# A ten-stage model on one core: the last stores are waited for by one engine, and runs of unread TensorE products get other lengths

## The chip, the core and the metric

The kernel runs on one core of a Trainium2 chip. The core has five engines that run side by side and meet by semaphores: TensorE (PE in the profile; its weight loads are PEld), VectorE (DVE), ScalarE (ACT), GpSimd (POOL) and SyncE (SP), which only issues transfers. An engine's queue is named with a q (ACTq). Sixteen DMA engines move data between the device memory and the on-chip memory. TensorE's clock has two levels, 1.2 and 2.4 GHz; the profile calls the granted clock 0.50 and 1.00. The metric is the time of one execution on the device in microseconds (us), lower is better.

## The reference

A batch of 16 images of 3 x 96 x 96 and 16 texts of 32 tokens becomes h, 16 x 69 tokens of width 256, and passes four layers, each an attention-like part and a feed-forward part, every part on a normalised copy and added back:

```
h = concat(patch_embedding(image), text_encoder(tokens))      # 16 x 69 x 256
h = h + selective_scan(norm(h));   h = h + two_group_mixture(norm(h))
h = h + sparse_attention(norm(h)); h = h + ternary_mlp(norm(h))
h = h + sign_attention(norm(h));   h = h + dequantised_mlp(norm(h))
h = h + top32_attention(norm(h));  h = h + sigmoid_mixture(norm(h))
```

The change touches the mixture of the first layer and the top-32 attention of the last. In the mixture each of the 1104 tokens is routed, in each of two groups, to the best two of 32 experts:

```
scores = softmax(x @ router)                    # 1104 x 32, twice
weight, expert = top_k(scores, 2)
ys = (silu(x[tok] @ wg) * (x[tok] @ wu)) @ wd   # rows sorted by expert
out[tok] += ys * weight
```

In the last attention each of 16 heads keeps, for each query, only the 32 largest of the causal scores before the softmax.

## The kernel before

The program is a row of stages. Each is opened by `stage` (L87 and on) as a block in which every engine has its own list of instructions; at its end each engine runs a closing instruction (DRAIN, line L94 in the profile), tells GpSimd, and GpSimd releases all of them into the next stage. The semaphores of a stage are used again two stages later, after a clearing by GpSimd; a few with fixed numbers live through the whole program (`y_cleared`, `pairs_landed`, `gathered`, `fetched`).

`keep_warm(nc, m, bank, products)` (L184, its product is L188) issues that many products of 128 x 128 by 128 x 512 in bfloat16 into a bank of the product memory that nothing reads. They stand in TensorE's list like any other work.

`mixture0` is made of these stages, in this order:

- `layernorm`, then `route` (L1233): TensorE makes the router's logits, ScalarE and VectorE choose the experts; with `sigmoid` false TensorE ends with 88 unread products.
- `dispatch` (L1370), called placing in this text: VectorE works out for each of the 12 tiles of 92 tokens the block of 128 rows and the place in it that each (token, expert) pair gets. Then, per tile t, VectorE makes `block_hot` (L1522) and `place_hot` (L1525), ScalarE `token_hot` (L1450), and TensorE multiplies them into one bank (L1432); there are two buffers of each. VectorE reads the bank at L1527. In front of the first of these products stand the expert table's transpose (L1425) and 34 unread products.
- `run_blocks` (L1547): about 76 blocks of 128 rows in rounds of four. GpSimd gathers a block's rows (L1623), SyncE fetches the expert's weights (L1612, L1614) when the buffer's last user is done, TensorE turns the rows (L1640), multiplies (L1650, L1658), VectorE and ScalarE work between, and ScalarE issues the store of the block's result from its own queue (L1679), with `stored[r]` telling of its landing. TensorE starts with 24 unread products. GpSimd ends by waiting for `stored` of all four buffers (L1631).
- `combine` (L1732), called collecting: GpSimd gathers, for 9 tiles of 128 tokens, the four stored rows of each token (36 gathers, L1760, a ring of 16 buffers that lies partly where `run_blocks` had its results); VectorE weighs and adds them (`weigh`, L1792, L1794); TensorE turns each sum (`turn_sum`, L1894) and VectorE adds it to h (`add_sum`, L1801). In between, by tile, the three compute engines prepare the next feed-forward part's ternary weights (`weights_beside`; on TensorE `turn_up` after tiles 3 and 4, L1873 and L1874, and `turn_down` after tiles 5 and 6, L1883). The next stage is attention 1's layer norm, whose first products are L241.

`attend_top` (L2177) is the last attention. Over 16 batches, shifted against one another by `staged`, TensorE makes the scores of batch b + 3, turns the weights of batch b and makes the output of batch b - 1; VectorE finds the top 32 (`mark`), GpSimd spreads queries (L2233), subtracts and divides, and ScalarE copies scores, takes exp (L2373) and copies the turned weights (L2384, L2388), in one queue. `turn(b)` runs unread products while batch b + 4's scores are awaited or were just taken: 40 for batch 0, 7 for later ones.

```python
            def scores(b):
                bank = SCORES + b % 2
                pe.wait_ge(q_out_ready, b + 1)
```

Of the kernel before, what the change touches and what calls it, by code (L numbers as in the profile page):

```python
# [537 lines left out]
def setup(nc, m, d):  # L538
# [13 lines left out]
    m.pairs = nc.dram_tensor("pairs", (N, 8), F32).ap()  # L552
    m.pairs_landed = nc.alloc_semaphore("pairs_landed", num=GATHER_SEM + 59)
# [679 lines left out]
def route(nc, m, groups, experts, w, sigmoid, meanwhile=None):  # L1233
# [15 lines left out]
    with stage(nc, "logits_ready", "logits_taken", "exp_ready", "route_step", "parts_ready", "turned",  # L1249
# [5 lines left out]
        def _(pe):  # L1255
# [9 lines left out]
            if not sigmoid:  # L1265
                keep_warm(nc, m, 4, 88)
                return
# [102 lines left out]
def dispatch(nc, m, d):  # L1370
# [29 lines left out]
    with stage(nc, "both_ready", "sums_ready", "step", "slots_known", "place_ready", "block_ready",  # L1400
# [6 lines left out]
        def _(pe):  # L1407
# [19 lines left out]
            keep_warm(nc, m, 6, 34)  # L1427
# [119 lines left out]
def run_blocks(nc, m, d, blocks):  # L1547
# [16 lines left out]
    def value(i, r, more=0):  # L1564
        return i * ROUND + (r + more)
# [23 lines left out]
    with stage(nc, "weights_0", "weights_1", "weights_2", "weights_3", "downs_0", "downs_1", "downs_2", "downs_3",  # L1589
# [27 lines left out]
        @block.gpsimd  # L1617
        def _(pool):
            def gather(i, r):
                wait(pool, idled, i, r, 0)  # L1620
                wait(pool, index_ready, i, r, 1)
                nc.gpsimd.tensor_tensor(m.idle, m.idle, m.idle, ALU.add).then_inc(idled, 1)  # L1622
                pool.indirect_dma_start(xr[r], None, x_rows, bass.IndirectOffsetOnAxis(ap=idx[r], axis=0),  # L1623
                                        bounds_check=N - 1, oob_is_err=False).then_inc(gathered[r], 16)

            def step(i, r, until=2 * ROUND):
                if r + ROUND < until:
                    gather(*shifted_by(i, r, ROUND))
            last = all_rounds(pool, step, ROUND)
            for r in range(ROUND):  # L1630
                pool.wait_ge(stored[r], last * 16 + 16)  # L1631
# [42 lines left out]
        def _(act):  # L1674
            def store(n, r):
                at = n * P if isinstance(n, int) else act.snap(n * P)
                act.wait_ge(y_ready, n + 1)
                act.wait_ge(m.y_cleared, 16)
                act.dma_start(y_rows[bass.ds(at, P), :], y[r]).then_inc(stored[r], 16)  # L1679

            def step(i, r, until=2 * ROUND):
# [8 lines left out]
                if not isinstance(n, int) or n >= 0:  # L1690
                    store(n, (r - 1) % ROUND)
# [7 lines left out]
            store(value(last, 0, ROUND - 1), ROUND - 1)  # L1699
# [32 lines left out]
def combine(nc, m, blocks):  # L1732
# [16 lines left out]
    with stage(nc, "weighed", "sum_turned", "sum_taken", "step", "inverse_ready", "divided", "summed", "scaled",  # L1749
# [5 lines left out]
        def _(pool):  # L1755
            for n in range(4 * NWIDE_T):
# [110 lines left out]
        def _(pe):  # L1867
# [19 lines left out]
            def turn_sum(t):  # L1887
                n = token_rows(t)
                pe.wait_ge(weighed, 4 * (t + 1))
# [287 lines left out]
def attend_top(nc, m, v_bias):  # L2177
# [39 lines left out]
    with stage(nc, "cleared", "q_half_ready", "room_cleared", "mask_ready", "q_out_ready", "v_out_ready", "scores_ready", "scores_taken",  # L2217
# [77 lines left out]
        def _(pe):  # L2295
            def scores(b):
                bank = SCORES + b % 2
                pe.wait_ge(q_out_ready, b + 1)
# [18 lines left out]
            def turn(b):  # L2317
                if b >= 1:
                    pe.wait_ge(turned_taken, b)
                if has(b + 3):  # L2320
                    pe.wait_ge(scores_taken, b + 4)
                    keep_warm(nc, m, LAST_T, 7 if b else 40)
# [685 lines left out]
```

## Time and profile before

| | |
|---|---|
| median of 3 runs | 1571.03 us (1569.22 to 1571.53) |
| profiled execution: time, span | 1570.81 us, 1569.0 us |
| mean granted clock of TensorE | 0.951 |
| TensorE busy | 1357.6 us, 87% of the span |
| VectorE busy | 818.8 us, 52% |
| ScalarE busy | 598.1 us, 38% |
| GpSimd busy | 531.8 us, 34% |
| unread products (L188), recorded | 589, 164.8 us busy |

The profile is of one execution; its time includes 1.8 us around the span. Starts are counted in us from the span's start. An engine's busy time does not say what bounds a stage: the waits and the order of the instructions do. A few per cent of TensorE's records can be missing, so a run of 88 products may be shown with 86. In a time-ordered row, the bracket at the end gives the engine's idle time before the row and what ended it.

### The profile page before, as it was taken

To read this page: it belongs to the slowest core of one execution; us is meant where nothing else is said; L and a number is where in the kernel's file an instruction comes from. 1 tells how busy PE (TensorE), PEld (TensorE's weight loads), DVE (VectorE), ACT (ScalarE), POOL (GpSimd) and SP (SyncE) were. 2 spreads that over 40 slices of the span, in tenths; PEclk is the share of its full clock that TensorE was granted. 3 is DMA by queue.
4 is the path that set the end of the run, shared out by engine and by line. 5 is a ranking of instruction groups with operands and counts; after the bars stand their busy time and mean duration, and the time that the engine had idled before them with its cause. 6 is when DMAs were issued, how large, how long until landed. Compare 5 with 4: busy or idle time off the path is not lost. (4 is left out here: it accounts for less than half of the span.)

```text
span 1569.0 us, 23875 instructions
## 1 busy us (share of the span) xinstructions
PE 1357.6 (87%) x8142; PEld 896.7 (57%) x8220; DVE 818.8 (52%) x1943; ACT 598.1 (38%) x1373; POOL 531.8 (34%) x655
## 2 busy tenths in 40 slices
PE   7999998967888799988846899899999968779998
PEld 4766775523444456777724578666666535446554
DVE  2123124779999857334345559523331469964222
ACT  3353435864656412233321134351341123334233
POOL 1000001259999800555537056100001057740000
PEclk9999999989999998899965899999999989999999
DMA  8111106200000021699932000110000200000000
GB/s 284 37 38 64 54 1 264 99 0 0 1 1 1 1 83 31 184 291 288 290 115 83 27 1 2 55 54 1 1 28 0 107 1 2 2 1 1 1 0 29
DMA packets 54910, 99.01 MB, mean 63 GB/s; under 512 B 11527, under 2 KB 33720, under 8 KB 52384
## 3 DMA queue, kind: packets, MB, share of 16 engines
q1 hardware_dynamic: 38304, 78.21, 14.5%
q0 software_dynamic: 5568, 9.60, 2.4%
q10 hardware_dynamic: 10944, 9.97, 1.8%
q8 instruction: 57, 0.93, 0.2%
q14 instruction: 37, 0.30, 0.1%
HBM read 76.75 MB, written 26.41 MB: 66 GB/s over the span
## 5 line engine op out<-in xcount | busy, mean ns | idle before, releaser
L188 PE MATMUL ps<-pick,ident_bf 128*128 128x512 bf16 x589 | 164.8, 392 | 37.6 <-ACT big L2369 13.0
L188 PEld LDWEIGHTS ps<-pick,ident_bf 128*128 128x128 bf16 x667 | 64.0, 102 | 106.8 <-issue 22.8
L1175 POOL TENSOR_TENSOR s<-s,wa 128x690 f32<-128x690 f32 (+1 forms) x64 | 107.2, 1692 | 16.4 <-DVE s L1211 15.3
L1079 PE MATMUL ps<-s,ident 128*128 128x345 f32 (+1 forms) x256 | 96.8, 490 | 17.6 <-POOL s L1175 17.3
L1650 PE MATMUL ps<-big 128*128 128x128 f32 x608 | 84.7, 282 | 21.6 <-DMA big<-in_experts 11.5
L1650 PEld LDWEIGHTS ps<-big 128*128 128x128 f32 x608 | 73.6, 191 | 32.9 <-issue 21.8
L913 POOL TENSOR_TENSOR xn<-s 128x1104 f32<-128x1104 f32 x2 | 5.0, 2514 | 257.6 <-SPq L94 257.6
L1623 POOL DMA_INDIRECT big<-x_rows,block_idx x76 | 77.8, 1024 | 32.0 <-POOL idle L1622 22.5
L293 PE MATMUL ps<-big,wa 128*128 128x256 f32 (+1 forms) x352 | 86.0, 405 | 0.6 <-ACT s L234 0.6
L1123 ACT ACTIVATE s<-big,small 128x340 f32<-128x340 f32 (+1 forms) x120 | 64.8, 591 | 34.4 <-DVE s L1211 22.7
L293 PEld LDWEIGHTS ps<-big,wa 128*128 128x128 f32 x352 | 66.7, 190 | 18.4 <-issue 0.8
L415 ACT ACT_TABLE_LOAD x15 | 19.2, 1283 | 145.2 <-PEq L94 145.2
L2725 POOL TENSOR_TENSOR xn<-s 128x368 f32<-128x368 f32 x6 | 5.6, 961 | 196.6 <-ACT s L234 196.6
L2828 DVE TENSOR_TENSOR big<-big,ps 128x368 f32<-128x368 f32 x48 | 25.7, 537 | 86.9 <-ACT big L2818 59.2
L1079 PEld LDWEIGHTS ps<-s,ident 128*128 128x128 f32 x256 | 44.9, 193 | 43.5 <-POOL s L1175 29.7
L2807 PE MATMUL ps<-big,wa 128*128 128x368 f32 x192 | 66.4, 474 | 1.6 <-DVE big L2828 1.6
L1211 DVE TENSOR_TENSOR_SCAN s<-s,ps 128x690 f32<-128x690 f32 (+1 forms) x40 | 66.6, 1679 | 0.7 <-ACT s L1123 0.7
L1727 DVE TENSOR_TENSOR big<-big,ps 128x128 f32<-128x128 f32 x76 | 21.8, 287 | 79.4 <-ACT big L1687 55.6
L530 DVE SCALAR_TENSOR_TENSOR big<-ps,lvec,big 128x256 f32<-128x256 f32 x16 | 7.7, 484 | 106.0 <-PE ps L293 106.0
L221 PEld LDWEIGHTS ps<-small,share 128*128 128x128 f32 x384 | 48.6, 191 | 17.9 <-DVE small L465 11.0
L221 PE MATMUL ps<-small,share 128*128 128x92 f32 (+1 forms) x384 | 50.9, 276 | 9.0 <-DVE small L465 6.2
L278 PE MATMUL ps<-big,wa 128*128 128x256 f32 x256 | 55.9, 379 | 0.0
(358 smaller groups left out, 3129.6 us busy)
## 6 DMA issues: line engine op xcount, KB each, us to landing
big<-in_experts SPq DMA_DIRECT2D x76, 256.0 KB
y_rows<-zeros SPq DMA_DIRECT2D x1, 13824.0 KB, 37.9
big<-in_experts SPq DMA_DIRECT2D x76, 128.0 KB
y_rows<-big ACTq DMA_DIRECT2D x76, 128.0 KB
wa<-in_w SPq DMA_DIRECT2D x8, 1024.0 KB, 4.8
wb<-in_pick SPq DMA_DIRECT2D x1, 2048.0 KB, 12.7
wa<-in_fc_q SPq DMA_DIRECT2D x2, 1024.0 KB, 6.2
wb<-in_mw SPq DMA_DIRECT2D x1, 2048.0 KB, 8.2
```

The source lines that it names most:

```text
L188: nc.tensor.matmul(m.bank(bank), m.ident_bf[:, :], m.pick[:, 0:BANK], start=True, stop=True)
L221: ins = nc.tensor.matmul(to[:, q * quarter:(q + 1) * quarter], m.share[:, q * P:(q + 1) * P], of, start=True, stop=True)
L278: ins = nc.tensor.matmul(m.bank(RING[g % 4], n), then.w(k, j), dst(k, o, n), start=k == 0, stop=k == KD - 1)
L293: ins = nc.tensor.matmul(m.bank(PAIRS[c][j], n), then.second_w(k, j), then.hidden[:, k, o:o + n], start=k == 0, stop=k == then.n_out - 1)
L1079: ins = nc.tensor.matmul(m.bank(Y, width[g]), m.ident[:, :], seen[s % 3][:, e * width[g]:(e + 1) * width[g]], start=False, stop=i == PAIRS ...
L1123: ins = nc.scalar.activation(tokens(to[:, e * width[g]:(e + 1) * width[g]])[:, :, 1:], tokens(delta[:, k, at[g]:at[g] + width[g]])[:, :, 1 ...
L1175: nc.gpsimd.tensor_tensor(both(seen[s % 3], width[g]), both(state[s % 3], width[g]), c_rows[:, 2 * i:2 * i + 2, 0:width[g]], ALU.mult).the ...
L1211: nc.vector.tensor_tensor_scan(state[s % 3][:, 0:w], rate, inflow, 0.0, ALU.mult, ALU.add).then_inc(scanned, 1)
L1623: pool.indirect_dma_start(xr[r], None, x_rows, bass.IndirectOffsetOnAxis(ap=idx[r], axis=0), bounds_check=N - 1, oob_is_err=False).then_in ...
L1650: ins = nc.tensor.matmul(m.ps[:, to:to + P], w[r][:, half * D + k * P:half * D + (k + 1) * P], xt[r][:, k * P:(k + 1) * P], start=k == 0, ...
L2807: ins = nc.tensor.matmul(m.bank(4 + 2 * (c % 2) + j, CW), w2[:, f, j * P:(j + 1) * P], hidden[u % 2], start=f == 0, stop=f == nf - 1)
L2828: nc.vector.tensor_tensor(hidden[u % 2], squared[u % 2] if c else early[f], m.bank(2 + (f // 2) % 2, CW), ALU.mult).then_inc(hidden_ready, 1)
```

## The change

It does five things.

1. GpSimd no longer waits for the four `stored` semaphores at the end of `run_blocks`. The stores of the last round tell a new semaphore with a fixed number, `last_stored`, and GpSimd waits for it (64, four times 16) at the head of `combine`, before its first gather. No other engine waits for it.
2. `route`: 88 unread products become 82. `dispatch`: the 34 in front of placing become 40.
3. `combine`, TensorE: in `turn_sum(t)`, before the wait for the weighed tile, 14 unread products for t = 5, 6 and 7, and 9 for t = 8. There were none.
4. `attend_top`, TensorE: 6 unread products in front of the scores of batches 1, 2 and 3. There were none.
5. `attend_top`, `turn(0)`: 40 unread products become 24.

```diff
--- before.py
+++ after.py
@@ -550,6 +550,7 @@
     m.zeros = nc.alloc_sbuf_tensor("zeros", [P, 4 * D], F32)
     m.x_rows = nc.dram_tensor("x_rows", (N, D), F32).ap()
     m.pairs = nc.dram_tensor("pairs", (N, 8), F32).ap()
+    m.last_stored = nc.alloc_semaphore("last_stored", num=GATHER_SEM + 57)
     m.pairs_landed = nc.alloc_semaphore("pairs_landed", num=GATHER_SEM + 59)
     m.y_rows = nc.dram_tensor("y_rows", (TABLE * P, D), F32).ap()
     m.y_cleared = nc.alloc_semaphore("y_cleared", num=GATHER_SEM + 58)
@@ -1263,7 +1264,7 @@
             if meanwhile:
                 meanwhile[1](pe, *meanwhile_sems)
             if not sigmoid:
-                keep_warm(nc, m, 4, 88)
+                keep_warm(nc, m, 4, 82)
                 return
             pe.wait_ge(parts_ready, 1)
             for g in range(groups):
@@ -1424,7 +1425,7 @@
             pe.wait_ge(experts_ready, 1)
             nc.tensor.transpose(m.ps[0:1, 7 * BANK:7 * BANK + TABLE], expert_col[0:TABLE, :],
                                 m.ident[0:TABLE, 0:TABLE]).then_inc(experts_turned, 1)
-            keep_warm(nc, m, 6, 34)
+            keep_warm(nc, m, 6, 40)
             for t in range(NROWT):
                 pe.wait_ge(place_ready, t + 1)
                 pe.wait_ge(token_ready, t + 1)
@@ -1626,9 +1627,7 @@
             def step(i, r, until=2 * ROUND):
                 if r + ROUND < until:
                     gather(*shifted_by(i, r, ROUND))
-            last = all_rounds(pool, step, ROUND)
-            for r in range(ROUND):
-                pool.wait_ge(stored[r], last * 16 + 16)
+            all_rounds(pool, step, ROUND)
 
         @block.tensor
         def _(pe):
@@ -1672,11 +1671,11 @@
 
         @block.scalar
         def _(act):
-            def store(n, r):
+            def store(n, r, done):
                 at = n * P if isinstance(n, int) else act.snap(n * P)
                 act.wait_ge(y_ready, n + 1)
                 act.wait_ge(m.y_cleared, 16)
-                act.dma_start(y_rows[bass.ds(at, P), :], y[r]).then_inc(stored[r], 16)
+                act.dma_start(y_rows[bass.ds(at, P), :], y[r]).then_inc(done, 16)
 
             def step(i, r, until=2 * ROUND):
                 n = value(i, r, 1)
@@ -1688,7 +1687,7 @@
                                          ACT.Silu).then_inc(silu_ready, 1)
                 n = value(i, r, -1)
                 if not isinstance(n, int) or n >= 0:
-                    store(n, (r - 1) % ROUND)
+                    store(n, (r - 1) % ROUND, m.last_stored if until == ROUND and r else stored[(r - 1) % ROUND])
                 n = value(i, r)
                 if not isinstance(n, int) or n >= 0:
                     wait(act, down_ready, i, r, 1)
@@ -1696,7 +1695,7 @@
                         act.wait_ge(stored[r], i * 16)
                     nc.scalar.copy(y[r], m.bank(4 + r % 2, D)).then_inc(y_ready, 1)
             last = all_rounds(act, step, 1)
-            store(value(last, 0, ROUND - 1), ROUND - 1)
+            store(value(last, 0, ROUND - 1), ROUND - 1, m.last_stored)
 
         @block.vector
         def _(dve):
@@ -1753,6 +1752,7 @@
 
         @block.gpsimd
         def _(pool):
+            pool.wait_ge(m.last_stored, 4 * 16)
             for n in range(4 * NWIDE_T):
                 rows = token_rows(n // 4)
                 if n >= ring:
@@ -1886,6 +1886,8 @@
 
             def turn_sum(t):
                 n = token_rows(t)
+                if t >= 5:
+                    keep_warm(nc, m, 6, 14 if t < 8 else 9)
                 pe.wait_ge(weighed, 4 * (t + 1))
                 if t >= 2:
                     pe.wait_ge(sum_taken, t - 1)
@@ -2295,6 +2297,8 @@
         def _(pe):
             def scores(b):
                 bank = SCORES + b % 2
+                if 1 <= b <= 3:
+                    keep_warm(nc, m, LAST_T, 6)
                 pe.wait_ge(q_out_ready, b + 1)
                 if b == 0:
                     pe.wait_ge(q_half_ready, 1)
@@ -2319,7 +2323,7 @@
                     pe.wait_ge(turned_taken, b)
                 if has(b + 3):
                     pe.wait_ge(scores_taken, b + 4)
-                    keep_warm(nc, m, LAST_T, 7 if b else 40)
+                    keep_warm(nc, m, LAST_T, 7 if b else 24)
                 else:
                     keep_warm(nc, m, LAST_T, 11)
                 pe.wait_ge(weights_ready, b + 1)
```

## Rows read from the trace of the kernel before

**Rows 1.** Windows: stretch, busy us by engine (instructions), granted clock, DMA share, GB/s

```profile
600.00:606.00 6.00, 5.95 (x37) 3.46 (x36) 3.81 (x17) 3.57 (x10) 0.00 (x0) 1.00 0.00 0
...
617.00:620.00 3.00, 3.00 (x18) 2.92 (x17) 2.35 (x6) 1.35 (x3) 0.00 (x0) 0.59 0.27 94
...
641.00:646.00 5.00, 4.55 (x28) 2.80 (x27) 0.88 (x4) 0.03 (x1) 2.02 (x3) 0.96 0.77 239
```

**Rows 2.** Time-ordered view, placing: start, us, engine, line, operation, [idle before<-its end]

```profile
606.73 7.50 PE L188 MATMUL ps<-pick,ident_bf 128*128 128x512 bf16 x33
...
614.69 0.68 DVE L1525 TENSOR_TENSOR big<-route_consts,big 92x512 f32<-92x512 f32 x1
...
615.60 19.61 PE L1432 MATMUL ps<-big 92*128 92x108 f32 x96 [1.38 <-ACT big L1450]
615.81 0.68 DVE L1525 TENSOR_TENSOR big<-route_consts,big 92x512 f32<-92x512 f32 x1
...
635.26 0.27 DVE L1527 TENSOR_SCALAR slot_token<-ps 128x108 int32<-128x108 f32 x1 [2.73 <-PE ps L1432]
```

**Rows 3.** Time-ordered view, block loop's opening; last, L1760's landing times

```profile
636.21 7.71 PE L188 MATMUL ps<-pick,ident_bf 128*128 128x512 bf16 x23 [0.99 <-PEq L94]
...
639.72 1.02 POOL L1623 DMA_INDIRECT big<-x_rows,block_idx  x1 [0.15 <-issue]
...
645.77 0.38 PE L1640 MATMUL ps<-ident,big 128*128 128x128 f32 x2
...
647.32 0.38 PE L1640 MATMUL ps<-ident,big 128*128 128x128 f32 x2
...
DMA to landing us min/median/max: 2.4/2.8/5.0
```

**Rows 4.** Time-ordered view, third attention's start

```profile
1284.75 11.38 PE L188 MATMUL ps<-pick,ident_bf 128*128 128x512 bf16 x40 [2.67 <-ACT big L2369]
...
1299.07 0.45 DVE L2460 SCALAR_TENSOR_TENSOR big<-s,big 128x276 f32<-128x276 f32 x1 [1.64 <-ACT big L2373]
```

**Rows 5.** Time-ordered view, end of routing

```profile
578.46 18.94 PE L188 MATMUL ps<-pick,ident_bf 128*128 128x512 bf16 x86
...
595.62 0.25 DVE L1329 TENSOR_SCALAR small<-small 92x24 f32<-92x24 f32 x2
```

**Rows 6.** Loop to collecting: time-ordered view; L1631, L94 in ns min/median/max

```profile
797.55 0.34 ACTq L1679 DMA_DIRECT2D y_rows<-big  x1
...
L1631 POOLq EVENT_SEMAPHORE  x2: 17/30/43, 798.3 to 799.3; - x2
...
L94 POOLq DRAIN  x1: 6274/6274/6274, 799.5 to 799.5; - x1
...
L94 POOLq DRAIN  x1: 18129/18129/18129, 846.4 to 846.4; - x1
...
806.07 2.29 DVE L1808 TENSOR_REDUCE big<-wb 128x8 f32<-128x2048 f32 x1 [10.06 <-PEq L94]
...
806.90 0.98 POOL L1760 DMA_INDIRECT big<-y_rows,pair_idx  x1 [19.88 <-DMA y_rows<-big]
```

**Rows 7.** Collecting, TensorE: a row of the windows, then time-ordered view

```profile
837.00:860.00 23.00, 23.00 (x67) 16.05 (x67) 10.89 (x16) 2.19 (x2) 18.13 (x17) 0.50 0.32 92
...
860.54 0.69 PE L1894 MATMUL ps<-ident,big 128*128 128x128 f32 x2
...
863.21 0.69 PE L1894 MATMUL ps<-ident,big 128*128 128x128 f32 x2 [0.28 <-DVE big L1794]
...
866.69 0.69 PE L1894 MATMUL ps<-ident,big 128*128 128x128 f32 x2 [1.08 <-DVE big L1794]
...
870.15 0.53 PE L1894 MATMUL ps<-ident,big 80*128 80x80 f32 x2 [2.77 <-DVE big L1794]
```

**Rows 8.** Time-ordered view, a layer norm's first products at either clock

```profile
247.98 3.95 PE L241 MATMUL ps<-h,mean_w 128*128 128x368 f32 x12 [1.03 <-PEq L94]
...
871.37 6.71 PE L241 MATMUL ps<-h,mean_w 128*128 128x368 f32 x12 [0.69 <-PEq L94]
```

## The prediction, made before the changed kernel was run

> **What bounds the kernel now.** I read the windows first, for the granted clock, then the time-ordered view on both sides of each edited line, then, by line, the instructions that close a stage, then the rows of the products that nothing reads (L188). One core runs stage after stage and all engines meet between stages, so a time is saved only where it ends a stage or holds its longest chain. The windows show three stretches at half clock that the edits touch: placing and the opening of the block loop, from about 617.8 us to 641.4 [rows 1]; all of collecting; the start of the third attention. The last two are taken up below with their rows. In the first the reader should see that TensorE had a gap just before, and in the first and the last that it comes back to full clock during unbroken products.
>
> **Cost of one unread product.** 33 recorded ones in 7.50 us, 0.38 of it the last one's own length, give 0.216 us each at full clock [rows 2]. At half clock twice that, 0.43. Of the 24 of [rows 3], begun low at 636.21, the clock came up near 641.4 (0.96 over 641 to 646, [rows 1]), 5.2 us in: 12 at 0.43 and 12 at 0.216 make 7.8, and the row has 7.71. The same split gives the 40 of [rows 4] 5.2 + 28 x 0.216 = 11.2, and the row has 11.38. So a stream that starts low runs 5.2 us low (12 products) before it runs high.
>
> **Routing, 88 to 82.** The 88 products end at 597.40; VectorE's last work ends at 595.87 [rows 5]. TensorE closes the stage, 1.5 us late. Six fewer at 0.216 take 1.3 us off, and TensorE is still last by 0.2, so all of it counts. Bounds 1.2 and 1.5. If the clock fell for want of them, the next stage's tiny products would pay under 1 us; the gap that follows keeps its length, so I count nothing.
>
> **Placing, 34 to 40.** The 34 end at 614.23, the placing products start at 615.60, waiting for the first hot tiles: 1.4 us idle, and then the clock goes to a half (0.59 over 617 to 620) [rows 1, 2]. VectorE's place steps start 1.12 us apart while the clock is full (614.69, 615.81), yet the reader of the twelve comes only at 635.26, 1.6 us a step, since TensorE's eight products a step then set the pace. Six more products last 1.3 us, until 615.5: they fill the gap and delay nothing. If the clock then holds, step twelve starts at 614.69 + 11 x 1.12 = 627.0; with 0.7 for the step, 0.2 to TensorE, at most one pace of 1.12 for the products and 0.1 to VectorE, the reader starts at 629.1. Saved: 6.1. The floor is zero, if the clock falls all the same; a gain beyond 6.1 is excluded by VectorE's own pace.
>
> **What that does to the next stage.** Its 24 unread products now start at full clock: 24 x 0.216 = 5.2 us instead of 7.7, so TensorE is free 2.4 us sooner. What is late next is the third gathered tile, needed at 645.77. It was issued at 639.72, and gathers land 2.4 to 5.0 us after issue by the nearest row, that of the collecting gathers [rows 3], thus at 642.1 to 644.7. The block loop is fed by transfers that start when a block's products are done, so the lead stays. I take 1.8, between 0 and 2.4.
>
> **Stores waited for elsewhere.** Line by line of [rows 6]: ScalarE issues the last store at 797.55; GpSimd's waits on the four stores pass at 798.3 and 799.3; its closing instruction then lasts 6.27 us; the others start at 806.07 and the first gather at 806.90. GpSimd had nothing to compute from 787.0 on (the gather's row says 19.88 us idle). Which part goes? The changed code does not hold GpSimd in this stage, so the 6.27 us start at about 787 and end at 793.3, under the last blocks. That needs the closing time to be GpSimd's own. The other closing instruction after gathers supports it: 18.13 us from 846.35, ending at 864.5, 3.0 us after the last gather issue at 860.54 + 0.90. Then ScalarE, whose last issue ends at 797.9, sets the barrier; with the 0.3 us from the end of GpSimd's 6.27 (805.78) to 806.07 as the price of the barrier, all but GpSimd start at about 798.3, 7.8 us sooner. GpSimd now waits for the landings at the head of its next stage, until 799.3; behind that wait stand all 36 gathers, and VectorE and TensorE wait for those. The first gather starts between 799.3 and 800.1 (with the 0.8 us that it took from 806.1 to 806.90), so the gathers move by 6.8 to 7.6; I take 7.1. VectorE's two reductions, 5.1 us, start at 798.3 and end at 803.4, about when the first four gathers have landed, so they stay covered. Lower bound zero, by the rival below.
>
> [...]
>
> **Collecting, 51 added products.** This stage is at half clock throughout (0.50 in the row from 837 to 860), and TensorE is busy all of those 23 us, with the products that turn the weights [rows 7]. From 860.54 to the last transposes at 870.15 it works 5.5 us and waits 0.28 + 1.08 + 2.77 = 4.1. The edit puts 14, 14, 14 and 9 products in front of the last four turns, each in front of a wait, so they are always run. First 14: 12 low and 2 high, 5.6 us. The other 37 high, 8.0. Together 13.6; they use up the 4.1 of waiting, and TensorE's own 5.5 us halve, 2.75. Net 13.6 - 4.1 - 2.75 = 6.8 us later. What comes back: the layer norm after it starts with twelve products that took 6.71 us at half clock and 3.95 at full [rows 8], 2.8. Net loss 4.0. Bounds: if the first 14 also run high, 2.6 less loss (1.4); if none of the 51 ever lifts the clock, 21.8 - 4.1 = 17.7 of loss.
>
> **Third attention.** 40 products hold TensorE from 1284.75 to 1296.1; ScalarE's exp of batch 2 stands behind the copies of batch 0, so VectorE waits 1.64 us at 1299.07 [rows 4]. That is the only stall there; otherwise VectorE is the bound. 16 fewer products free TensorE at least 3.5 us sooner (16 x 0.216), more than 1.64. Six in front of batches 1 to 3 last 1.3 us and fall in TensorE's waits. Gain 1.6, between 0 and 2.4 (two more waits of under 1 us stand nearby).
>
> **Sum.** -1.3 - 6.1 - 1.8 - 7.1 + 4.0 - 1.6 = -13.9 us. The profiled execution has a span of 1569.0 and a time of 1570.8; the median of the runs is 1571.03, so nothing has to be corrected between them: 1557.1. Its own range comes from the bounds above and from an allowance of 2 us for short dips of the clock elsewhere, which may come or go when all later work moves: 1554 to 1561.
>
> **Rivals.** *The placing clock falls anyway* (a program start that sits otherwise, or too thin products at the VectorE-set pace): 6.1 + 1.8 stay away, 1565.0. For it: a step's products leave TensorE partly idle. Against it: the stage before it alternates short pairs and stays at 1.00 [rows 1]. *The change does not do what its first words say*: the barrier is held until the same time by something outside GpSimd; 7.1 stays away, 1564.2. For it: 6.27 us with no work in sight. Against it: the second closing row. *The first collecting products start high or find more cover*: 2.6 more, 1554.5. *The collecting clock falls again between the products*: 37 x 0.216 = 8.0 more, and the 2.8 of the layer norm lost, 1567.9. The Trainium skill ("TensorE: Matmul & The Clock Gate", Part 4: PE-mode transpose) says that transposes do not count as busy in the same way, and here only transposes stand between the products. The row from 600 to 606 speaks against it: transposes and unread products in turn, clock 1.00. *Slower*: the moved edge between placing and the block loop leaves TensorE another gap of 1.4 us, and the loop, 76 blocks in 152 us (645 to 797) or 2.0 us each, loses its full clock and keeps running low. TensorE's own work for a block is 1.55 us at full clock (645.77 to 647.32, [rows 3]) and would be 3.0, so each low block costs 1.0 us; beyond 17 low blocks the kernel is slower than before, with all 76 it is 1633. Against it: the row from 641 to 646 shows the clock coming up with the loop's first products.
>
> **Chances.** Forecast 0.52; placing 0.14; barrier 0.12; cheaper collecting 0.11; collecting falls again 0.07; slower 0.02; several misses at once, about no change, 0.02. The range that holds 8 in 10 takes in the forecast, the cheap case, the barrier case and most of the placing case: 1552 to 1566. This kernel's runs tell a difference of 0.2%, 3.1 us. All cases but the last two are beyond that: faster 0.95, same 0.03, slower 0.02.
>
> **What would show it.** Right: clock 1.00 from the routing to the end of the block loop; place steps 1.12 us apart to the last; GpSimd's closing instruction before 797; the first gather 1.5 us after the last other engine's start or sooner; VectorE's 1.64 us gone. Wrong: a step of 1.6 us in placing; a hole of over 2 us before collecting; TensorE's last collecting turn less than 3 us or more than 10 us later, counted from the first gather. The number I trust least is the 6.8 us that collecting pays.

## The result, and the profile after

| | before | after |
|---|---|---|
| median | 1570.65 us of 4 runs (1569.22 to 1571.53) | 1556.86 us of 4 runs (1555.07 to 1561.97) |
| ratio after / before | | 0.9922, 95% interval 0.9894 to 0.995 |
| profiled execution: time, span | 1570.81, 1569.0 us | 1561.97, 1560.1 us |
| granted clock, mean | 0.951 | 0.962 |

The change makes the kernel 12 us faster by the ratio, between 8 and 17; the forecast was 1557.1. The profiled execution after is the slowest of its four, so its span has to be read with care: it is only 8.9 us shorter than the one before. From the page of the kernel after, the busy time of TensorE, the clock in 40 slices and the unread products, of which 720 are recorded:

```profile
PE 1371.1 (88%) x8273; PEld 894.9 (57%) x8273; DVE 818.5 (52%) x1943; ACT 599.2 (38%) x1373; POOL 534.3 (34%) x655
...
PEclk9999999989999999999965999999999989997999
...
L188 PE MATMUL ps<-pick,ident_bf 128*128 128x512 bf16 x720 | 203.2, 394 | 34.6 <-ACT big L2373 11.8
```

The 6 and the 5 in the middle of the clock's line are collecting. The columns of a windows' row are those of [rows 1]: the stretch and its length, then TensorE, its weight loads, VectorE, ScalarE and GpSimd, the granted clock, the DMA share and GB/s. First a row of the kernel before, placing, that [rows 1] lacks:

```profile
620.00:636.00 16.00, 15.22 (x72) 15.09 (x73) 9.47 (x19) 5.41 (x9) 0.00 (x0) 0.50 0.09 6
```

The kernel after, over placing, the block loop's opening and what follows the first of collecting's unread products:

```profile
617.00:620.00 3.00, 2.98 (x23) 2.54 (x22) 3.00 (x7) 1.61 (x4) 0.00 (x0) 1.00 0.32 89
620.00:636.00 16.00, 14.87 (x96) 10.69 (x96) 8.80 (x24) 5.84 (x8) 5.31 (x10) 1.00 0.32 76
...
641.00:646.00 5.00, 4.60 (x34) 3.80 (x33) 2.41 (x10) 1.78 (x7) 3.21 (x7) 1.00 0.90 237
...
860.00:880.00 20.00, 19.31 (x127) 12.17 (x126) 11.21 (x22) 5.19 (x11) 0.00 (x0) 1.00 0.16 53
```

In placing the clock is 1.00 where the kernel before had 0.59 (617 to 620, [rows 1]) and 0.50 (620 to 636). The last row, collecting's end and the start of the layer norm, stands at 1.00 too; before, collecting ran at 0.50 [rows 7]. The time-ordered view of the kernel after, placing and the loop's first products:

```profile
606.28 8.80 PE L188 MATMUL ps<-pick,ident_bf 128*128 128x512 bf16 x40
...
614.25 0.68 DVE L1526 TENSOR_TENSOR big<-route_consts,big 92x512 f32<-92x512 f32 x1
...
615.16 13.44 PE L1433 MATMUL ps<-big 92*128 92x108 f32 x96
615.37 0.68 DVE L1526 TENSOR_TENSOR big<-route_consts,big 92x512 f32<-92x512 f32 x1
...
628.64 0.27 DVE L1528 TENSOR_SCALAR slot_token<-ps 128x108 int32<-128x108 f32 x1 [1.38 <-PE ps L1433]
...
629.22 5.34 PE L188 MATMUL ps<-pick,ident_bf 128*128 128x512 bf16 x24 [0.61 <-PEq L94]
```

The 40 products end at 615.08 and the first placing product starts at 615.16, where [rows 2] had 1.38 us of waiting. The 96 placing products take 13.44 us, not 19.61, and VectorE reads the bank at 628.64. The loop's 24 products take 5.34 us, where [rows 3] had 7.71. Then the way into collecting, time-ordered view of the kernel after:

```profile
789.73 0.34 ACTq L1678 DMA_DIRECT2D y_rows<-big  x1
...
790.53 2.29 DVE L1808 TENSOR_REDUCE big<-wb 128x8 f32<-128x2048 f32 x1 [2.35 <-PEq L94]
...
791.67 0.98 POOL L1760 DMA_INDIRECT big<-y_rows,pair_idx  x1 [13.64 <-DMA y_rows<-big]
```

From the last store's issue to the first gather it is 791.67 - 789.73 = 1.94 us; [rows 6] give 806.90 - 797.55 = 9.35. GpSimd's closing instruction of this stage, by the view of line L94 (duration in ns, then its start), and the block loop's last gather, time-ordered view:

```profile
L94 POOLq DRAIN  x1: 7389/7389/7389, 776.9 to 776.9; - x1
```

```profile
777.00 1.03 POOL L1624 DMA_INDIRECT big<-x_rows,block_idx  x1 [0.26 <-issue]
```

The closing instruction still takes long, 7.39 us; but it begins at 776.9 and is over at 784.3, 5.4 us before the last store is even issued. It ends 6.28 us after the last gather has left GpSimd. Collecting's end, TensorE, time-ordered view of the kernel after:

```profile
845.40 5.70 PE L188 MATMUL ps<-pick,ident_bf 128*128 128x512 bf16 x14
...
850.94 0.38 PE L1896 MATMUL ps<-ident,big 128*128 128x128 f32 x2
...
852.03 3.19 PE L188 MATMUL ps<-pick,ident_bf 128*128 128x512 bf16 x14
...
856.14 3.19 PE L188 MATMUL ps<-pick,ident_bf 128*128 128x512 bf16 x14
...
859.38 2.11 PE L188 MATMUL ps<-pick,ident_bf 128*128 128x512 bf16 x9
...
861.33 0.30 PE L1896 MATMUL ps<-ident,big 80*128 80x80 f32 x2
...
862.32 3.95 PE L241 MATMUL ps<-h,mean_w 128*128 128x368 f32 x12 [0.69 <-PEq L94]
```

The reader should see that the waits of 0.28, 1.08 and 2.77 us that [rows 7] show before the turns are gone and that the turns now come behind the unread products: the last one at 861.33. The layer norm's twelve take 3.95 us, not 6.71 [rows 8]. The third attention, TensorE and then VectorE's step that had stood still for 1.64 us in [rows 4]:

```profile
1271.71 8.25 PE L188 MATMUL ps<-pick,ident_bf 128*128 128x512 bf16 x25 [2.81 <-ACT big L2373]
1279.80 0.60 PE L2333 MATMUL ps<-ident,big 128*32 128x128 f32 x4
...
1285.17 0.47 DVE L2464 SCALAR_TENSOR_TENSOR big<-s,big 128x276 f32<-128x276 f32 x1
```

VectorE's row has no bracket: it waits for nothing.

Adding it up stage by stage shows more than the total. The length of a stage is taken from the last closing instruction (L94) of the stage before it to its own last one; "again" is a second profiled execution of the changed kernel (below).

| stage | before | after | again |
|---|---|---|---|
| all up to routing | 574.03 | 574.88 | 574.74 |
| routing | 23.39 | 22.09 | 22.09 |
| placing | 38.14 | 31.97 | 31.97 |
| block loop | 170.23 | 161.32 | 159.81 |
| collecting | 65.30 | 71.77 | 71.87 |
| layer norm behind it | 42.72 | 39.95 | 39.95 |
| from there to the third attention | 349.49 | 348.63 | 348.66 |
| third attention | 143.90 | 143.45 | 143.46 |
| the two stages behind it | 49.75 | 53.53 | 49.76 |
| the rest | 111.84 | 112.34 | 111.99 |

The two rows before the last hold what was not forecast. The windows of the kernel after, at the attention's last batch and behind it:

```profile
1380.00:1383.00 3.00, 0.49 (x5) 0.34 (x5) 2.17 (x8) 0.60 (x1) 2.91 (x7) 1.00 0.00 0
1383.00:1386.40 3.40, 3.40 (x35) 2.09 (x36) 0.91 (x3) 1.54 (x7) 1.52 (x5) 0.50 0.00 0
1410.40:1417.00 6.60, 6.07 (x35) 3.47 (x28) 3.18 (x6) 1.13 (x2) 0.00 (x0) 0.50 0.00 0
1417.00:1427.00 10.00, 10.00 (x51) 8.62 (x51) 2.63 (x10) 1.30 (x4) 0.00 (x0) 0.50 0.01 2
```

In this execution the clock is at a half for 3.4 us at the attention's end, while VectorE does its last 0.91 us and then has finished, and from 1410.4 to 1427 us behind it, where the kernel before had only some 7 us at a half (1430 to 1437). That costs 3.8 us in stages that the change doesn't touch; in the second execution they take 49.76.

### The profile page after: what moved, and what is told of

It reads as the page before. It is cut to its first block and busy times, and to the rows that moved or that the text cites. A ratio compares the mean times of both kernels' runs of the same rounds, so it can differ in the third digit from the quotient of the medians.

```text
span 1560.1 us, 24055 instructions
## 1 busy us (share of the span) xinstructions
PE 1371.1 (88%) x8273; PEld 894.9 (57%) x8273; DVE 818.5 (52%) x1943; ACT 599.2 (38%) x1373; POOL 534.3 (34%) x655
## 5 line engine op out<-in xcount | busy, mean ns | idle before, releaser
L188 PE MATMUL ps<-pick,ident_bf 128*128 128x512 bf16 x720 | 203.2, 394 | 34.6 <-ACT big L2373 11.8
L188 PEld LDWEIGHTS ps<-pick,ident_bf 128*128 128x128 bf16 x720 | 69.2, 102 | 110.5 <-issue 23.1
L1176 POOL TENSOR_TENSOR s<-s,wa 128x690 f32<-128x690 f32 (+1 forms) x64 | 106.7, 1681 | 15.1 <-DVE s L1212 13.9
```

The source lines that it names most:

```text
L188: nc.tensor.matmul(m.bank(bank), m.ident_bf[:, :], m.pick[:, 0:BANK], start=True, stop=True)
L1176: nc.gpsimd.tensor_tensor(both(seen[s % 3], width[g]), both(state[s % 3], width[g]), c_rows[:, 2 * i:2 * i + 2, 0:width[g]], ALU.mult).the ...
```

## The experiments

Eleven runs follow, ten of them of new kernels. Executions of one kernel scatter widely: those of `no_stores` from 1556 to 1574 us, those of the kernel before, in the larger set taken with the first experiments, from 1557 to 1577. Ratios and their intervals are against the executions of the kernel before that were taken beside each run (medians 1571.05, 1571.7 and 1570.75). So the lengths of stages, which repeat to 0.1 us where the clock is the same, decide more than the times do. [rows 1] to [rows 8] stay the comparison.

**The changed kernel once more.** No edit.

> The changed kernel once more, to see what changes between executions of the same program. Theory, the stages' own lengths repeat to 0.1 us and the scatter of several us comes from stretches of half clock that lie at other places from one execution to the next: with 40 products placing is 32.0 us again, the block loop 161 and collecting with its layer norm 112; the attention's last batch or the projection differs by 1.5 to 2 us. Rival, placing is a matter of luck with 40 products as well: 38 us here. Median 1557 in either case, 1560 if placing falls often.

Measured: 1556.34 us, median of 9 (1549.86 to 1558.76), ratio 0.9917 (0.9887 to 0.9946). The stages are in the table above: as expected, placing 31.97 again, and 3.8 us less behind the attention. The median holds over 13 executions in all.

**The first part alone.** Before, with only

```diff
-            for r in range(ROUND):
-                pool.wait_ge(stored[r], last * 16 + 16)
...
         @block.gpsimd
         def _(pool):
+            pool.wait_ge(m.last_stored, 4 * 16)
```

and the stores' semaphore.

> The kernel before with the first part of the change alone (the last four stores told to their own semaphore, GpSimd waits at the head of collecting). Theory, GpSimd's closing instruction is its own work and now runs under the last blocks: the first gather of collecting comes 1.4 us after ScalarE closes the block loop, where it came 8.8 us after, so 7.4 us less than before, about 1563.2. Rival, something outside GpSimd holds the barrier and only the other edits let it go: no gain, 1570.6. Second rival, the earlier gathers collide with the last stores and give some back: between the two, collecting longer than its 65 us.

Measured: 1560.96 us, median of 10; ratio 0.9937 (0.9909 to 0.9965), which is 5.5 to 14.3 us less and holds the 7.4. The median's 10 us are more than that; some of it may be that the clock in placing, of which more below, held more often here. The last store is issued at 790.12 and the first gather starts at 792.06, 1.94 us as in the changed kernel; collecting takes 65.71 us (65.30 before). Both rivals fall. But the profile also showed what nobody had asked for, time-ordered view, TensorE in placing:

```profile
607.24 7.50 PE L188 MATMUL ps<-pick,ident_bf 128*128 128x512 bf16 x33
616.13 13.44 PE L1433 MATMUL ps<-big 92*128 92x108 f32 x96 [1.38 <-ACT big L1451]
```

This kernel is the kernel before, instruction for instruction, up to the block loop. It has the old 34 products and the same 1.38 us without work, and still its placing products take 13.44 us: the clock held.

**The first part taken back.** The changed kernel with the four waits at the end of the loop and none in `combine`.

> The changed kernel with GpSimd's four waits back at the end of the block loop and none at the head of collecting. Theory, GpSimd's closing instruction of 6.3 us stands in front of the next stage again: first gather 8.8 us after ScalarE closes, 7.4 us more than the changed kernel, about 1564.3. Rival, the closing time shrinks when the stage's last gather lies further back: less than 4 us more.

Measured: 1561.95 us, median of 10, against 1556.86 and 1556.34 for the changed kernel: 5 to 6 us more, ratio 0.9963 (0.9933 to 0.9993). Last store's issue 786.94, first gather 796.29: 9.35 us, so 7.41 more, as expected. GpSimd's closing instruction by the view of L94:

```profile
L94 POOLq DRAIN  x1: 6274/6274/6274, 788.9 to 788.9; - x1
```

It starts at 788.9, 12 us after the loop's last gather has left GpSimd (776.59), and lasts 6.27 us all the same. The rival of a shrinking time falls.

**Placing with 34 products, all else changed.**

```diff
-            keep_warm(nc, m, 6, 40)
+            keep_warm(nc, m, 6, 34)
```

> The changed kernel with 34 unread products in front of placing, as before the change. Theory, the 1.4 us of idle TensorE let the clock fall: placing 6.2 us longer (from 32.0 to 38.2), the block loop's opening 1.2 longer, about 1564.3 in all. Rival, the clock held in the changed kernel because that execution's stages lie otherwise in time and not for the six products: placing stays at 32 us, about 1556.

Measured: 1559.36 us, median of 10 (1554.76 to 1570.82), ratio 0.9932 (0.9901 to 0.9962). That is between the two expectations, and the profile is of its slowest execution. TensorE, time-ordered view, and the windows:

```profile
610.34 7.50 PE L188 MATMUL ps<-pick,ident_bf 128*128 128x512 bf16 x33
619.22 19.61 PE L1433 MATMUL ps<-big 92*128 92x108 f32 x96 [1.38 <-ACT big L1451]
```

```profile
619.00:621.00 2.00, 1.77 (x14) 1.65 (x15) 2.00 (x4) 1.07 (x3) 0.00 (x0) 1.00 0.27 97
621.00:625.00 4.00, 4.00 (x22) 3.93 (x20) 3.08 (x6) 1.63 (x3) 0.00 (x0) 0.52 0.33 74
625.00:637.00 12.00, 12.00 (x58) 12.00 (x58) 7.92 (x13) 4.59 (x7) 0.00 (x0) 0.50 0.07 4
```

The length of the products and the gap are those of `stores_alone` to 0.01 us, yet here the clock falls and the 96 products take 19.61. So 34 products do not decide it: with them the clock falls in some profiled executions and holds in others. The three such profiles are of three kernels; two of them, the kernel before (it fell) and the first part alone (it held), have the same instructions up to here.

**40 products alone.** The kernel before with 40 in place of 34 and nothing else.

> The kernel before with 40 unread products in front of placing in place of 34, and nothing else. Of three profiled executions with 34 products placing took 38.1 us in two and 32.0 in one, with the same 1.38 us of idle TensorE in all three; of seven with 40 it took 32.0 in all. Theory, the 40 take the bad case away and leave the good one: placing 32.0 here, and the median lower by the share of bad cases times 6.2 + 1.8 us, with 34 products bad in some two of three executions thus by 4 to 6 us, 1566; the executions near 1560 stay where they are. Rival, the clock at placing has to do with what else the changed kernels do: placing 38 in this profile, the median 1571.

Measured: 1564.71 us, median of 12, ratio 0.9952 (0.9931 to 0.9972), 4.4 to 10.8 us less. Placing took 31.97 us. The rival falls. Over all profiled executions: with 40 products placing took 31.96 to 31.98 us in ten of ten, with 34 it took 38.1 in two and 31.97 in one.

The executions that were not profiled tell their mean granted clock, and a placing at half clock (24 us of 1569) takes 0.008 off it. Of 64 executions of the kernel before taken beside these runs 14 have a mean of 0.959 or more and 50 of 0.957 or less; with the 40 products 11 of 12 have 0.959 or more. That fits a fall in about three of four executions, and 50/64 of 8 us is 6.2. In the changed kernel it seems to fall less often: going back to 34 cost 2.5 to 3.0 us by the medians (1559.36 against 1556.86 and 1556.34), about a third of 8. The intervals overlap, and why the share should differ is open.

The same profile shows something about the third attention. It has the old 40 products in `turn(0)`, but its clock came up there after 3.3 us of them and not after 5.2: they took 10.63 us, and VectorE's step waited 0.50 us, not 1.64. So the stall, too, had a size that depends on where the clock happens to rise.

**Collecting without its 51 products.**

```diff
-                if t >= 5:
-                    keep_warm(nc, m, 6, 14 if t < 8 else 9)
```

> The changed kernel without the 51 unread products in collecting. Theory, they cost 6.4 us in the stage and give 2.8 back in the layer norm behind it: 3.6 us less than the changed kernel, about 1553.3; collecting ends 6.4 us sooner and the layer norm is 2.8 us longer. Rival, the clock that they raised pays further on too: no difference, 1556.9.

Measured: 1555.07 us, median of 10, ratio 0.9895 (0.9862 to 0.9928). By time alone this can't be told from the changed kernel. By stages it can: collecting 65.54 us where the changed kernel has 71.77, the layer norm 41.69 where it has 39.95. The 51 cost 6.2 us and gave 1.7 back here, and 2.8 against the kernel before, whose layer norm ran low for longer. Behind that, no stage is shorter with them by more than what comes and goes anyway. Over all profiles with the 51 and the rest of collecting as it is, the two stages take 110.4 to 111.8 us together (five profiles, mean 111.1), without them 106.8 to 108.6 (four, mean 107.7): a loss of 3.5 us in the mean, between 1.8 and 5.0.

**18 more products, ahead of the work that is slow.** In the kernel after, TensorE waits 6.29 us before the turn of tile 3 and then works on the weights for 23 us at half clock: 16 pairs of products, L1873 and L1874, each written in the code as an ordinary product with the identity and one of 16 rows added to it. One pair in the time-ordered view of the kernel after:

```profile
823.38 0.80 PE L1873 MATMUL ps<-ident,big 128*128 128x128 f32 x2
824.10 0.79 PE L1874 MATMUL ps<-s,wb 16*128 16x128 f32 x2
824.82 0.80 PE L1873 MATMUL ps<-ident,big 128*128 128x128 f32 x2
```

```diff
             def turn_sum(t):
+                if t == 3:
+                    keep_warm(nc, m, 7, 18)
```

> The changed kernel with 18 unread products more, in front of the turn of tile 3 in collecting, where TensorE waits 6.3 us. Theory, they lift the clock before the 32 products that turn the weights, which take 23 us at half clock and then 12; the gathers (36 of 1.27 us) become the bound of the stage and it ends some 11 us sooner: about 1546. Rival A, VectorE and the gathers already bound the stage (VectorE waits for those products in any case only 3 to 5 us at a time): a gain under 3 us. Rival B, the clock falls again under products that are all transposes: no gain, or 1.5 us lost.

Measured: 1553.0 us, median of 4, ratio 0.9892 (0.9831 to 0.9953); collecting 66.61 us, 5.2 less than in the profiled execution of the change (3.8 to 5.3 less than in the five profiles with it), half of what was expected. The windows of this kernel:

```profile
811.00:815.40 4.40, 4.40 (x12) 1.64 (x11) 2.75 (x5) 0.00 (x0) 3.49 (x4) 0.50 0.23 68
815.60:822.20 6.60, 6.60 (x34) 4.40 (x32) 5.95 (x6) 0.55 (x1) 5.69 (x4) 1.00 0.28 81
822.60:836.00 13.40, 13.40 (x40) 9.36 (x39) 5.34 (x11) 1.24 (x2) 10.20 (x11) 0.50 0.34 99
```

The 18 bring the clock up at 815.5. It falls again at 822.4, although TensorE is busy for every microsecond of the 6.6 between. Neither the theory nor rival A: the clock did what rival B said, and still with a gain, since some six of the 16 pairs had been done at full clock by then. Rival B's reason, products that are all transposes, is not what stands in the code: half of the products are of 16 rows, and the other half are not `transpose` instructions.

**One unread product to each pair.** The 16 pairs are L1874 and L1875 here, since one line was added.

```diff
                 for i in range(4):
                     ...
+                    keep_warm(nc, m, 7, 1)
                     nc.tensor.matmul(to, tmp_fc[:, j, k * P:(k + 1) * P], m.ident[:, :], start=True, stop=False)
...
+                if t == 3:
+                    keep_warm(nc, m, 7, 18)
                 if t >= 5:
-                    keep_warm(nc, m, 6, 14 if t < 8 else 9)
+                    keep_warm(nc, m, 6, 6)
```

> The changed kernel with 18 unread products in front of the turn of tile 3, one unread product in front of each of the 16 pairs that turn the weights, and 6 instead of 14, 14, 14 and 9 in front of the turns of tiles 5 to 8. Theory, the clock fell in the run before because nothing but those pairs stood there: with an unread product to each pair it stays up, the 16 pairs take 17 us where they took 19.4 with 18 products ahead and 23 without, and collecting and its layer norm together about 102 us (before 108.0, changed kernel 111.7): about 1547. Rival, the pairs pull the clock down all the same, and then 16 products more cost 6.9 us: collecting 70 or more, 1557 or later.

Measured: 1544.28 us, median of 4 (1542.55 to 1546.62), ratio 0.985 (0.9801 to 0.99). Collecting 59.05 us, with its layer norm 100.7 (expected 102). The six instead of 14, 14, 14 and 9 are part of that; how much is theirs was not run apart. The windows, and TensorE's time-ordered view:

```profile
813.00:817.20 4.20, 4.20 (x12) 1.52 (x10) 3.13 (x4) 0.00 (x0) 3.57 (x3) 0.50 0.20 62
...
820.00:835.00 15.00, 15.00 (x81) 10.87 (x79) 10.56 (x15) 2.19 (x2) 11.96 (x11) 1.00 0.32 89
```

```profile
813.01 6.17 PE L188 MATMUL ps<-pick,ident_bf 128*128 128x512 bf16 x18
...
821.68 0.39 PE L188 MATMUL ps<-pick,ident_bf 128*128 128x512 bf16 x1
821.91 0.38 PE L1874 MATMUL ps<-ident,big 128*128 128x128 f32 x2
822.22 0.48 PE L1875 MATMUL ps<-s,wb 16*128 16x128 f32 x2
```

A pair with its unread product takes 822.64 - 821.68 = 0.96 us, where a pair alone takes 824.82 - 823.38 = 1.44 us at half clock (early18's pairs at full clock: 0.83): more work in less time. The rival falls.

**The wait before the last tile filled.** The same kernel with 20 in front of the last turn, and without the sixes of the attention.

```diff
-                    keep_warm(nc, m, 6, 6)
+                    keep_warm(nc, m, 6, 6 if t < 8 else 20)
...
-                if 1 <= b <= 3:
-                    keep_warm(nc, m, LAST_T, 6)
```

> The kernel with one unread product to each pair, and with 20 instead of 6 in front of the turn of the last tile, where TensorE waits 3.5 us, and without the six products in front of the third attention's scores of batches 1 to 3. Theory, the 20 fill the wait (4.3 us less what passes by), the clock holds into the layer norm (39.95 us, it was 41.65) and collecting keeps its 59.05 or takes 0.5 more; the attention loses nothing: 1.5 us less, about 1542.8. Rival, the turn of the last tile now comes late behind the 20: collecting 60 to 61 and no gain.

Measured: 1542.75 us, median of 6 (1539.74 to 1547.54), ratio 0.9827 (0.9797 to 0.9858). TensorE, time-ordered view:

```profile
843.31 4.48 PE L188 MATMUL ps<-pick,ident_bf 128*128 128x512 bf16 x20
847.88 0.36 PE L1899 MATMUL ps<-ident,big 80*128 80x80 f32 x2
```

Collecting stays at 59.04 and the layer norm is back at 39.96. This is the best version: 28 us below the kernel before and 14 below the change. Its interval and that of the run before overlap; the two stages say that the step is real. It holds two edits; the stages that were measured tell only of the 20.

**The third attention without the sixes.**

```diff
-                if 1 <= b <= 3:
-                    keep_warm(nc, m, LAST_T, 6)
```

> The changed kernel without the six products in front of the scores of batches 1 to 3, the 24 kept. Theory, VectorE's stall of 1.64 us was the queue behind the 40 products and the sixes do nothing for it: VectorE's last work 133.3 us after the stage's start as in the changed kernel (135.1 before), the time the same, 1557. Rival, the sixes hold the clock at the stage's start: without them the first products run low as in the kernel before and the stall of 1.64 stays.

Measured: 1553.22 us, median of 7, ratio 0.9914 (0.9876 to 0.9952). The stall is gone here too; VectorE's last work comes 132.65 us after the stage's start, with the sixes 133.33, before 135.10. The rival falls: with 24 products the sixes aren't needed, and they bring nothing or cost up to 0.7 us. All ten profiles with 24 are without the stall.

**Fewer gathers.** In collecting, GpSimd issues 18 gathers of 36, and VectorE doesn't wait for those left out; the sums then read rows that were not gathered, so only the times of this kernel mean something.

```diff
+                if n % 4 >= 2:
+                    continue
...
-                    dve.wait_ge(m.fetched[n % ring], 16 * (n // ring + 1))
+                    if q < 2:
+                        dve.wait_ge(m.fetched[n % ring], 16 * (n // ring + 1))
```

> The changed kernel with two of the four gathers for each tile left out in collecting (18 of 36; the sums then read two stale rows). Theory, GpSimd's closing time grows with the gathers that the stage issued (76 gathers, 6.28 us after the last one; 36 gathers, 3.07): with 18 it ends 1.5 us after the last gather. Rival, it waits for the last gather to land: 2.5 to 3.1 us as before. In passing: collecting's start no longer waits for gathers.

Measured: one execution, 1550.51 us. The closing instruction ends at 822.01, the last gather has left GpSimd at 819.62: 2.39 us. With 36 gathers it is 3.04 to 3.2 us in nearly all profiles (4.24 in one), with 76, where it starts at once, 6.28 to 6.32 (6.61 in one). So it grows with the gathers, but not in proportion, as the theory had it; and the rival, that only the landing is waited for, isn't enough.

The traces show what it consists of in this stage, if one counts from the landing of the last gather. With 18 gathers that lands at 821.23, and the closing instruction ends 0.78 us later; with 36 it ends 1.51 us after the last landing in each of the twelve profiles, the one with 4.24 included (landing 861.40, end 862.91). And in the program's first stage, with 4 gathers, it ends 0.21 us after (19.86 and 20.07 in the kernel after). So here it waits for the last landing and then takes 0.04 us for each gather that was issued. In the block loop it takes more for each, 6.27 / 76 = 0.083 us, where all had landed long before; what makes that difference stays open.

## Why the prediction was right, and where it was right by luck

The time came out within 0.3 us of the forecast. The steps, in the order of the sum:

- *Routing, -1.3*: 23.39 to 22.09, -1.30.
- *Placing, -6.1*: -6.17 between the two profiled executions, with the pace of 1.12 us (615.37 - 614.25) to the last step, as worked out. But the working took for a fixed property of the kernel before what is a toss in it: placing with 34 products holds its clock in one profiled execution and loses it in another. The change is worth 6.2 us only against the second kind. The rival named a program start that sits otherwise as something that could decide the clock; that something outside these products decides it with 34 is shown, that it is the program's start is not.
- *The loop's opening, -1.8*: ScalarE closes 162.53 us after the stage's start before and 161.32 after, -1.2; over the eleven profiled executions that entered the loop at full clock it is 161.1 in the mean and over the two that entered low 163.0, -1.9. The eleven lie between 159.8 and 161.8, a spread as large as the term, so its size is not well known.
- *The gathers, -7.1*: -7.41, shown from both sides (the part alone, and taken back). The barrier lies where it was put. The rival, something outside GpSimd that ends the 6.27 us, has against it the run `no_stores`, with the four waits at the loop's end again: GpSimd had no work under way for 12 us, and the closing instruction took 6.27 us from its own start all the same.
- *Collecting, +6.8 and -2.8*: from the first gather to the last turn 63.25 us before and 861.33 - 791.67 = 69.66 after, +6.4; the layer norm -2.8. Net +3.6, forecast +4.0; over all profiles +3.5 in the mean, from 1.8 to 5.0. The first 14 products took 5.70 us where 5.6 was worked out. The rival that transposes between the products pull the clock down did not come true: with them the clock stayed at 1.00. It fell in `early18` in collecting's middle, where only the 16 pairs stand, but those are not `transpose` instructions and are no case of this rival.
- *The attention, -1.6*: VectorE's last work comes 1.77 us sooner. But the stall of 1.64 us was again taken for a fixed property: with the same 40 products it was 1.68 in one further profile and 0.50 in another, whose clock rose sooner. The stage's end depends on something else: in executions without a low stretch at its end it takes 141.5 to 141.9 us with the change (four profiles) and 143.9 to 144.0 without (two), -2.1; in the profiled execution 3.4 us at half clock at its end take 1.6 of it back and -0.45 is left. Such a stretch stands in six of the ten profiles with the change and in one of the three without. Whether the change makes it more frequent is open; over all profiles the stage is some 1.6 us shorter in the mean (142.9 against 144.5).
- *Not in the sum*: the low stretches elsewhere. The allowance of 2 us for them was too small. The profiled execution lost 3.8 us to one behind the attention. One at 1.4 to 1.6 us comes or goes in several of the text encoder's stages, so that the same code up to routing took between 570.4 and 580.2 us over the profiled executions.

Against the profiled execution before the sum was -13.9, and the profiled execution after has -8.8; the 5 us between them are mainly the 3.8 behind the attention, the 1.15 that the attention fell short and the 0.85 at the start. The medians, -13.8 with the 4 runs of each, agree better than the working deserves. By stages the parts that come every time are -1.3 and -7.4; collecting's +3.6 and the attention's -2.1 are those of one pair of profiles and of the executions without a low stretch. Together that is -7.2. Placing and the opening bring -8 where the kernel before would have lost its clock. The 40 alone measured -6 by the medians (the interval reaches from 4.4 to 10.8), so it loses it in most executions. That the medians met the forecast to 0.3 us is thus luck in part: a loss that comes in some three of four executions was put in whole. What made up for it is not shown.

## What to carry to other kernels

A queue whose engine has nothing to compute at a stage's end should also have nothing to wait for there: its closing instruction can be the long one, and it only counts if it starts last. Unread products are worth their time in front of slow TensorE work and inside it, in gaps where TensorE waits anyway (mix20: 59.0 us for a stage of 65.3), and cost it at the end, where the chain runs through them. Where a profile shows a clock falling after a short gap, look at a second execution before counting on it: what one trace shows may be one side of a toss, and removing the toss is worth only its share. The same holds for a stall behind work whose length depends on when the clock rises.

## What the runs showed of the hardware

- GpSimd's closing instruction takes 6.27 us after 76 gathers in the block loop, even when the last of them lies 12 us back (`no_stores`). In collecting it ends 1.51 us after the last of 36 gathers has landed, in twelve profiles of twelve, and 0.78 us after the last of 18 (one profile); in the first stage 0.21 us after the last of 4.
- TensorE's clock falls from full to half under unbroken work: 6.6 us with TensorE busy throughout, and then 0.50, when from 816.96 on only the pairs (a 128 x 128 product with the identity and a product with 16 rows, both in 4-byte numbers) are in its list (`early18`, one profile). With one unread 128 x 512 product in bfloat16 to each pair it stays at 1.00 for all 15 us looked at (`mix6`; in `mix20`, too, it doesn't fall before collecting's end).
- Of two executions with the same products to 0.02 us and the same 1.38 us gap one kept the clock and one lost it (`stores_alone` and the kernel before, which have the same instructions up to there). What differs between them no view shows.
